# Edge stage of a graph network: one tile of 128 source rows in sixteen steps fetched row by row by SyncE

### What is the reference?

```python
for _ in range(3):                                # three mean aggregations
    h = segment_sum(h[src], dst, N) / max(count, 1)
x1 = layernorm(x + h)
fs, fr = mlp_flux(x1[src]), mlp_flux(x1[dst])     # 64 -> 64 -> 64 -> 64 -> 128, layer norm
a = mlp_a((x1[src] + x1[dst]) * 0.5)              # 64 -> 64 -> 64 -> 64 -> 64, layer norm
flux = 0.5 * (fs.nvec + fr.nvec) - 0.5 * a * (x1[src] - x1[dst])
out = layernorm(x1 + (x1 + segment_sum(flux, dst, N)))
```

### What does the change do?

Once in sixteen steps (steps 18, 34, ..., 402) tile 0 is no longer gathered by GpSimd. Over the fifteen SyncE steps before, SyncE loads the 128 source ids from SBUF into registers, eight or twelve a step, and issues one DMA for each row into `lone_rows`. In the sixteenth it waits for all of them and for the free slot, and copies the block into `rows`. GpSimd issues seven gathers in that step and waits for the copy ahead of the last. The loops of SyncE and GpSimd now unroll sixteen steps in place of eight.

```diff
--- before.py
+++ after.py
@@ -109,14 +109,19 @@
 JL = J - J0
 assert 0 < DONE < PAIRS - 1 and JL > 1 and HS - RB > DONE_PEEL
 CLEARS = 101
+LONE = 2 * RB
+LONE_AT = (HS - 1) % LONE
+LONE_FIRST = LONE_AT + LONE
+LONE_QUEUES = 4
+assert E - (HS - 1) * HE >= P and DONE_PEEL + 2 * RB == LONE_FIRST + 2 * LONE + 1
 Z = T * C // CLEARS
 
 
 class Chunk:
 
 
-    def __init__(self, r, place, ring=NB):
-        self.r, self.place, self.ring = r, place, ring
+    def __init__(self, r, place, ring=NB, twice=0):
+        self.r, self.place, self.ring, self.twice = r, place, ring, twice
         self.c = r * ring + place
         self.b, self.b2 = place % ring, place % 2
         self.turn = r + place // ring
@@ -139,6 +144,16 @@
     with eng.Fori(0, (total - peel) // ring) as r:
         for j in range(ring):
             body(Chunk(r, peel + j, ring))
+
+
+def double_turns(eng, body, total, peel):
+
+    assert (total - peel) % (2 * RB) == 0
+    for c in range(peel):
+        body(Chunk(0, c, RB))
+    with eng.Fori(0, (total - peel) // (2 * RB)) as r:
+        for j in range(2 * RB):
+            body(Chunk(2 * r, peel + j, RB, r))
 
 
 def early(h, n):
@@ -242,7 +257,7 @@
                     nc.all_engine_barrier()
                     later_layers(nc, A, XP2, XP3, x_parts, rcnt, src_at, near_at, values, win, x, T5, X1, Y3, eps_col, ident,
                                  fWh, fbh, fWo, fbo, flw, flb, aWh, alw, alb, ET, et, et_in)
-                edge_pass(nc, T5, X1, Y3, ET, et, et_in, NEAR16, BASE, BASE_F, ACC, ident, eps_col, aWh, abh, aWo, abo, cnt, alw, alb, out)
+                edge_pass(nc, src, T5, X1, Y3, ET, et, et_in, NEAR16, BASE, BASE_F, ACC, ident, eps_col, aWh, abh, aWo, abo, cnt, alw, alb, out)
             nc.all_engine_barrier()
         held.close()
         with nc.Else():
@@ -1750,7 +1765,7 @@
     return Chunk((c - DONE_PEEL) // RB, DONE_PEEL + (c - DONE_PEEL) % RB, RB)
 
 
-def edge_pass(nc, T5, X1, Y3, ET, et, et_in, NEAR16, BASE, BASE_F, ACC, ident, eps_col, aWh, abh, aWo, abo, cnt, alw, alb, out):
+def edge_pass(nc, src, T5, X1, Y3, ET, et, et_in, NEAR16, BASE, BASE_F, ACC, ident, eps_col, aWh, abh, aWo, abo, cnt, alw, alb, out):
 
     LAG = 4
     BACK = STORE_LAG
@@ -1760,6 +1775,7 @@
         sb = lambda name, shape, dt=F32: ctx.enter_context(nc.sbuf_tensor(f"edge_{name}", shape, dt))
         ps = lambda name, shape: ctx.enter_context(nc.psum_tensor(f"edge_{name}", shape, F32))
         rows = sb("rows", [P, RB, TL, W5])
+        lone_rows, lone_ids = sb("lone_rows", [P, W5]), sb("lone_ids", [1, P], I32)
         near = sb("near", [WK, RB, HE], BF16)
         yd = sb("yd", [WK, 4, 2, 3 * C], BF16)
         sel_t = sb("sel_t", [WK, 2, HE], BF16)
@@ -1810,6 +1826,8 @@
         ring = lambda name, n: [sem(f"{name}{b}") for b in range(n)]
         gathered = ring("gathered", RB)
         near_in, yd_in = ring("near_in", 2), ring("yd_in", 4)
+        lone_ids_in, lone_in, lone_placed = sem("lone_ids_in"), ring("lone_in", LONE_QUEUES), sem("lone_placed")
+        lone_number = lambda h: h.twice + (h.place - LONE_AT - 1) // LONE
         n_loaded = 16 * (2 * (2 + 3 + 1) + 4)
         block = ctx.enter_context(nc.Block())
 
@@ -1852,10 +1870,44 @@
                 sp.sem_inc(sems["storing"], 1)
                 sp.dma_start(out[bass.ds(2 * P * pair, 2 * P), :].rearrange("(j p) c -> p j c", p=P), res[:, :, :]).then_inc(sems["done_out"], 16)
 
+            def list_lone(h):
+
+                sp.dma_start(lone_ids[:, :], src[bass.ds((h.c + LONE - 1) * HE, P)].rearrange("(o e) -> o e", o=1)).then_inc(lone_ids_in, 16)
+
+            def fetch_lone(h, turn):
+
+                n = lone_number(h)
+                if turn == 0:
+                    sp.wait_ge(lone_ids_in, 16 * (n + 1))
+                    sp.sem_inc(sems["storing"], 1)
+                    if not early(h, LONE_AT + 2):
+                        sp.wait_ge(lone_placed, 16 * n)
+                        sp.sem_inc(sems["storing"], 1)
+                rows_to = lambda k: 8 * k + 4 * (k > 7) + 4 * (k > 14)
+                mine = range(rows_to(turn), rows_to(turn + 1))
+                nodes = nc.values_load_multi_w_load_instructions(lone_ids[0:1, mine.start:mine.stop], engines=(mybir.EngineType.SP,),
+                                                                 min_val=0, max_val=N - 1)[1]
+                for i, node in zip(mine, nodes):
+                    sp.dma_start(lone_rows[i:i + 1, :].rearrange("o (a c) -> o a c", a=2), T5[bass.ds(node, 1), :].rearrange("o (a c) -> o a c", a=2))\
+                        .then_inc(lone_in[i % LONE_QUEUES], 16)
+
+            def place_lone(h):
+
+                n = lone_number(h)
+                for q in range(LONE_QUEUES):
+                    sp.wait_ge(lone_in[q], 16 * P // LONE_QUEUES * (n + 1))
+                    sp.sem_inc(sems["storing"], 1)
+                sp.wait_ge(sems["raw_made"], h.c - RB + 1)
+                sp.sem_inc(sems["storing"], 1)
+                sp.dma_start(rows[:, h.b, 0, :], lone_rows[:, :]).then_inc(lone_placed, 16)
+
             def step(h):
+                lone_turn = (h.place - LONE_AT - 1) % LONE
                 if not early(h, 4):
                     sp.wait_ge(sems["tp_made"], h.c - 3)
                     sp.sem_inc(sems["storing"], 1)
+                if lone_turn == 0 and not early(h, LONE_AT + 1):
+                    list_lone(h)
                 if h.place % 4 == 0:
                     if not early(h, RB):
                         sp.wait_ge(sems["v_made"], h.c - 4)
@@ -1881,7 +1933,12 @@
                         sp.dma_start(x_own[:, :, :], X1.rearrange("(j p) c -> p j c", p=P)[:, bass.ds(2 * pair, 2), :]).then_inc(sems["done_in"], 16)
                     elif turn == 1 and not early(h, DONE_PEEL + RB):
                         out_of_pair(pair - 1)
-            chunks(sp, step, HS, RB, DONE_LAG + 1)
+                if not early(h, LONE_AT + 1):
+                    if lone_turn < LONE - 1:
+                        fetch_lone(h, lone_turn)
+                    else:
+                        place_lone(h)
+            double_turns(sp, step, HS, DONE_PEEL + 2 * RB)
             tiles = lambda a: a.rearrange("(j p) c -> p j c", p=P)[:, J0:J, :]
             sp.dma_start(end_own[:, :, :], tiles(T5)).then_inc(sems["end_rows_in"], 16)
             sp.dma_start(end_x[:, :, :], tiles(X1)).then_inc(sems["end_rows_in"], 16)
@@ -1913,11 +1970,15 @@
                 if not early(h, RB):
                     pool.wait_ge(sems["raw_made"], h.c - RB + 1)
                 pool.sem_inc(sems["issued"], 1)
-                for t in range(TL):
+                lone = h.place % LONE == LONE_AT and not early(h, LONE_FIRST)
+                for t in range(1 if lone else 0, TL):
+                    if lone and t == TL - 1:
+                        pool.wait_ge(lone_placed, 16 * (lone_number(h) + 1))
+                        pool.sem_inc(sems["issued"], 1)
                     pool.indirect_dma_start(rows[:, h.b, t, :], None, T5,
                                             bass.IndirectOffsetOnAxis(ap=et[:, h.b, 0, t:t + 1].bitcast(I32), axis=0))\
-                        .then_inc(gathered[h.b], 16)
-            chunks(pool, step, HS, RB)
+                        .then_inc(gathered[h.b], 32 if lone and t == TL - 1 else 16)
+            double_turns(pool, step, HS, LONE_FIRST + 1)
 
         @block.tensor
         def _(pe):
```

### What did one profiled run look like?

The page is one execution under the profiler, slowest core; times in us unless marked ns, Lnnn a source line. Parts: engine busy times, 40 slices in busy tenths (PEclk is TensorE's granted clock), DMA queues, the critical chain, the costliest instruction groups (busy, mean ns, idle before and its releaser), DMA issues.

```text
span 7170.5 us, 160364 instructions
## 1 busy us (share of the span) xinstructions
PE 5422.6 (76%) x50131; PEld 4411.8 (62%) x50131; DVE 4867.3 (68%) x9655; ACT 2628.9 (37%) x5446; POOL 5190.0 (72%) x5066
## 2 busy tenths in 40 slices
PE   2699999999999999956666666666666666666665
PEld 2599999999999999934444444444444444444443
DVE  6899898933223555566777777777777777777776
ACT  0588888920000111123333333333333333333333
POOL 4588887847775777377777777777777777777774
PEclk6799999999999999978888788888888888888887
DMA  5333333346666777566666666666666666666664
GB/s 158 119 139 138 138 137 136 140 169 226 229 228 214 236 238 247 191 158 164 163 168 162 167 166 163 167 165 168 163 167 162 170 163 165 164 165 168 162 168 117
DMA packets 569079, 1224.66 MB, mean 171 GB/s; under 512 B 332063, under 2 KB 406539, under 8 KB 542073
## 3 DMA queue, kind: packets, MB, share of 16 engines
q0 software_dynamic: 212704, 619.72, 32.1%
q1 hardware_dynamic: 306572, 560.61, 23.4%
q10 hardware_dynamic: 49405, 38.76, 1.8%
HBM read 1020.91 MB, written 197.70 MB: 170 GB/s over the span
## 4 chain that ended last, share of the span: by engine, by line
POOL 27%; issue 13%; PE 9%; DMA 6%; ACT 1%; ACTq 1%; POOLq 0%; DVE 0%; SPq 0%; DVEq 0%
POOL edge_rows L1917 27%; DMA edge_rows<-node_table,edge_et 5%; PE edge_mp L1945 4%; PE edge_zp L1956 1%; PE edge_tp L1934 1%; PE edge_tp L1937 1%; ACT edge_h L2021 1%; DMA node_sums<-edge_seg 1%; PE edge_sums_ps L1971 1%; ACTq L1817 0%; PE edge_zp L1953 0%; ACT edge_sq L2028 0%; ACT edge_rows L2014 0%; POOLq L1914 0%; POOLq L139 0%
## 5 line engine op out<-in xcount | busy, mean ns | idle before, releaser
L1917 POOL DMA_INDIRECT edge_rows<-node_table,edge_et x3224 | 3069.6, 952 | 982.7 <-issue 938.2
L1934 PE MATMUL edge_tp<-ident,edge_yc 128*128 128x128 f32 x1612 | 558.8, 363 | 1419.3 <-ACT edge_h L2021 1377.2
L1371 PE MATMUL two_acc<-x_parts,win 128*128 128x192 bf16 x16072 | 1383.2, 247 | 20.2 <-issue 11.0
L859 POOL DMA_INDIRECT two_rows<-x_parts,src_at x1120 | 1062.5, 949 | 450.9 <-issue 340.3
L1371 PEld LDWEIGHTS two_acc<-x_parts,win 128*128 128x128 fp8e4 x16072 | 1340.1, 98 | 31.5 <-issue 21.7
L1934 PEld LDWEIGHTS edge_tp<-ident,edge_yc 128*128 128x128 f32 x1612 | 292.9, 182 | 1510.6 <-issue 1300.2
L2013 ACT ACTIVATE edge_yc<-edge_rows 128x512 f32<-128x512 f32 x403 | 253.9, 630 | 2574.5 <-DMA edge_rows<-node_table,edge_et 2504.7
L1945 PE MATMUL edge_mp<-edge_h,edge_W 128*128 128x512 f32 x1612 | 1146.8, 851 | 7.5 <-ACT edge_h L2021 7.5
L1091 ACT ACTIVATE win<-one_count 128x784 fp8e4<-128x784 f32 x1312 | 1071.3, 825 | 145.1 <-PE one_count L1042 80.3
L859 POOL DMA_INDIRECT one_rows<-x_parts,src_at x560 | 862.0, 1539 | 182.7 <-issue 169.4
L2160 DVE TENSOR_REDUCE edge_ssq<-edge_sq 128x8 f32<-128x512 f32 x403 | 276.3, 686 | 992.8 <-ACT edge_sq L2028 989.1
(11 more groups left out here) (334 smaller groups left out, 7580.6 us busy)
## 6 DMA issues: line engine op xcount, KB each, us to landing
win<-adjacency SPq DMA_DIRECT2D x80, 3136.0 KB
adjacency<-win SPq DMA_DIRECT2D x41, 3136.0 KB
edge_near<-near_ids SPq DMA_DIRECT2D x101, 768.0 KB, 6.9
edge_rows<-node_table,edge_et POOLq DMA_INDIRECT x3224
two_rows<-x_parts,src_at POOLq DMA_INDIRECT x1120
node_table<-two_row SPq DMA_DIRECT2D x49, 322.0 KB
edge_own<-node_table SPq DMA_DIRECT2D x46, 322.0 KB
edge_yd<-y_parts SPq DMA_DIRECT2D x806, 12.0 KB
```

The costliest lines, as they stand in the source:

```text
L859: pool.indirect_dma_start(rows[:, b % ring, e, :], None, XP.rearrange("p (j c) -> (p j) c", c=3 * C), bass.IndirectOffsetOnAxis(ap=src_at[ ...
L1371: mm = pe.matmul(acc[b][:, half * 3 * C:(half + 1) * 3 * C], win[:, b, half, j, :].bitcast(FP8), now[:, j, :], start=(j == 0), stop=(j == ...
L1917: pool.indirect_dma_start(rows[:, h.b, t, :], None, T5, bass.IndirectOffsetOnAxis(ap=et[:, h.b, 0, t:t + 1].bitcast(I32), axis=0))\
L1934: pe.matmul(to, yc[:, h.b % 2, 2 * pr:2 * pr + 2, :].rearrange("p t c -> p (t c)"), ident[:, :], is_transpose=True, start=True, stop=False)
```

### How fast was the old version?

| what | value |
|---|---|
| measured median | 7168.07 us |
| span of the profiled execution | 7170.5 us |
| GpSimd busy | 5190.0 us (72%) |
| TensorE busy / weight loads | 5422.6 us (76%) / 4411.8 us (62%) |
| VectorE busy | 4867.3 us (68%) |
| ScalarE busy | 2628.9 us (37%) |
| edge stage, 5000 to 5500 us: GpSimd / VectorE / TensorE / ScalarE busy | 379.03 / 358.62 / 325.54 / 173.89 us |
| same stretch: granted TensorE clock, DMA share | 0.82, 0.63 |
| SyncE's queue, 5000 to 7000 us, waiting for the turned step (line 1858) | 1231.8 us |

### What happened to the run time?

The kernel needs nearly the same time, 0.40% less.

The changed kernel takes 7139.07 us (median of four runs, 7136.3 to 7140.53) against 7167.8 us before in the same set, 28.7 us less. The ratio is 0.9960, with a 95% interval of 0.9948 to 0.9972: a small gain, 0.4%, and clear of the noise.

The account below looks back on a forecast made before the run. GpSimd's gather issue was taken to set the edge stage's pace. From 7168.1 us, 31.4 us for 25 gathers go and 3 us on GpSimd and 1 us in the tail are added: 7140.7 us, expected 7141, between 7131 and 7172.

Parts of the forecast that it names:

- One gather costs 1.257 us and all 25 lie on the path: Edge stage, GpSimd: 25 of 3224 gathers go, each 1.257 us and all on the path, saving 31.4 us.
- The rest adds about 4 us: GpSimd's added wait and semaphore increment cost 2 to 3 us in all; placing in the tail adds perhaps 1 us.
- The time of SyncE's work is hidden: Edge stage: SyncE runs about three steps ahead of TensorE, so longer steps of twelve rows should be absorbed.
- SyncE stays below 130 of 160 us in sixteen steps: SyncE's queue, edge stage: 75 to 97 us for rows plus about 33 us of present work stays below 130 us.
- The term that was too small: SyncE's present work in sixteen edge steps: about 33 us, from 32 issues at 0.76 and some sixteen at 0.59.
- The pair of issues that takes 1.52 us: SyncE's queue: two issues with an address load take 1.52 us, read as 0.76 us each.
- 128 rows cost 75 to 97 us: SyncE's queue, sixteen edge steps: 128 row issues, at 0.59 us apart or 0.76 each, cost 75 to 97 us.
- The price of 0.76 us a row: SyncE's queue: each issue with an address load costs 0.76 us, taken for the 128 rows.
- The strongest way to the other side: Edge stage: rows at 1.1 us need 174 of 160 us, GpSimd waits, near 7500 us; slower had chance 0.15.

### Why was the prediction right, and the step of it that was wrong?

The main cause: in the edge stage GpSimd's issue of gathers sets the time, one start every 1.257 us without a break, and the change takes 25 of 3224 of them away, 31.4 us. With those gathers left out and nothing fetched in their place the kernel took 7137.86 us, against 7164.63 us for the kernel before on the same chip, a ratio of 0.9962; with the whole change the ratio is 0.9960.

- "One gather costs 1.257 us and all 25 lie on the path": held. After the change the stream is as dense as before (1.256 us each), and its last gather starts at 7072.0 us where it started at 7107.9. The total fell by 28.7 us, against the 27.4 us forecast (7168.1 to 7140.7).
- "The rest adds about 4 us" (3 for GpSimd's added wait, 1 in the tail): not resolved. The added wait on GpSimd shows no gap beyond the ordinary 0.30 us. With the loops lengthened to sixteen steps and nothing else the ratio to before was 1.0003 (0.9994 to 1.0012), with SyncE's new work and no gather taken out 1.0005 (0.9996 to 1.0014); each interval holds both nothing and some microseconds.
- "The time of SyncE's work is hidden": held for the outcome. All fetches and copies with no gather taken out took 7168.35 us against 7164.63.
- "SyncE stays below 130 of 160 us in sixteen steps": wrong, and this is the step that failed. In a round of sixteen steps, which takes 159.3 us, it works 157 to 158 us. Its waits in the last 21 rounds with the change (3706 to 7050 us) are 50.1 us, 2.4 us a round, which leaves 157. And with one register load more in each step, some 9 us a round, these rounds became 166.7 us long with no wait of SyncE left in them, so 158 is what the change needs without that load. That kernel rose to 7294.87 us: 21 rounds, each 7.4 us longer, make up 155.5 of the 155.8 us that it takes more than the change as it is.
- The term that was too small is SyncE's work besides the rows, put at 33 us. The trace of the kernel before already had more: its queue waited 6.8 us a step (2405.2 us in 354 steps; the gaps of the other 39 steps of that stretch are as long, with no releaser named), so 109 of the 160.9 us of sixteen steps were free and 52 used. The pair of issues that takes 1.52 us was read as two loads and two issues, 0.76 us each. It holds two issues of 0.32 us but only one of the loads, so the starts of the two are 1.2 us apart, and 32 such issues cost 38 us and not 24. Rows and this work together are 149 us. The change adds some 8 us more that were put at nothing, and no run splits them: among them are the copy, the id list and their waits; a turn of the longer loop, about 3 us; and slower loads of the destination numbers, 443 ns in place of 269 at the median.
- "128 rows cost 75 to 97 us": right at its upper end, and by luck. Thirteen batches of eight and two of twelve take 13 x 5.95 + 2 x 8.82 = 95 us, a little more as some batches take 3.5 us where the quick ones take 3.15, so about 97. The price of 0.76 us a row was taken from the misread pair. An issue in a batch is cheaper, (3.15 - 0.29) / 7 = 0.41 us, but eight ids need 2.8 us ahead of it: one load of about 0.53 us for all, and 0.147 + 0.018 us of register work and bounds assertion for each id, with gaps between. Together that is 0.74 us a row. The prediction's own 97 and the 52 that the trace of before shows would have said "nearly full", 8 to 9 us under what was found.
- The Trainium skill, DMA: Bandwidth & Descriptors, section "Latency and other measured facts", puts the floor of a `tensor_load` near 600 ns. The loads here are shorter: those of eight or twelve ids took 526 ns at the least and 535 at the median, and those of one number in the kernel before 263 and 269 ns.
- "The strongest way to the other side is a row that costs 1.1 us, and GpSimd then waits for the placed block": it was nearer than its text suggests. SyncE had about 2 us to spare in 159, so a row dearer by 0.02 us would have used them up, and that it fitted was in part luck. Its mechanism was named wrongly too: when SyncE falls behind, GpSimd does not wait for the copied block (4.9 us in all, 0.3 us each time) but for its index data, which queue behind the fetches in SyncE's stream (160.1 us in all, with the extra load in each step).

The Trainium skill, DMA: Bandwidth & Descriptors, section "Issuing engines are not separate DMA queues", says that DMAs from all issuers end on the same sixteen DMA engines and that spreading the issue saves only sequencer time. The traces agree as far as they go: between 5000 and 5500 us the DMA engines are no less busy with the change (a share of 0.64 against 0.63), and what was saved is GpSimd's issue time.

### What carries over to other kernels?

Where one engine's issue stream is dense, the gain of taking a piece out is the spacing of its starts times the number of pieces, and it can be read ahead of time. The engine that takes the work over has to be budgeted from how long it waited before, not from a count of its issues, since loads, register arithmetic and loop turns don't show as busy. When its waits are nearly gone after the change, as here (2405.2 to 86.2 us), the gain is there, but the next half microsecond a step is paid for the most part (7.4 of some 9 us a round). A second tile in the same sixteen steps, another 97 us by the rows measured here, would not fit on this engine; that is an estimate and was not tried.

### What did the runs show of the hardware that was not expected?

- The same 128 rows cost GpSimd 1.26 us in one indirect DMA and SyncE about 97 us in 128 issues, more than seventy-five times as much; it pays only because SyncE's time was free.
- A turn of SyncE's loop costs some 3 us once its body holds sixteen steps. With the change 0.11 us pass from the end of a copy to the next issue in the first steps, which stand ahead of the loop (timeline of SyncE's queue):

```profile
3387.11 0.53 SPq L1902 DMA_DIRECT2D edge_rows<-edge_lone_rows  x1
3387.75 0.40 SPq L1875 DMA_DIRECT2D edge_lone_ids<-in_src  x1
```

Where the loop turns back between the two, it is 4.0 us (5617.07 to 5621.05). The branch and what follows it, in the kernel before (eight steps to a turn) and then with the longer loops alone (sixteen, nothing fetched), 5000 to 5500 us:

```profile
L139 SPq COMPARE_BRANCH  x6: 45/45/45, 5064.5 to 5466.7; - x6
L139 SPq FUSED_REGOPS  x6: 50/55/60, 5064.8 to 5467.0; - x6
```

```profile
L154 SPq COMPARE_BRANCH  x3: 53/53/53, 5144.7 to 5466.2; - x3
L154 SPq FUSED_REGOPS  x3: 69/69/69, 5147.9 to 5469.4; - x3
```

The first takes 0.3 us from start to start and the second 3.2, with no fetch in it, so it comes with the longer body and doesn't need the rows. GpSimd's loop of sixteen steps, whose steps hold far fewer instructions, turned in 0.2 us in the same stretch (5000.7 to 5000.9), so the number of steps alone isn't it. The instruction queue's traffic goes the same way, 0.95 MB before, 1.84 MB with the longer loops alone and 2.70 MB with the change. Why a long body turns slowly stays open. In sixteen steps SyncE loses 3.2 us once where it lost 0.3 us twice, more than all the room that it has left.
